# Two transformer layers on one core: another table of steps for the second layer

**Profile.** The page is one execution under the profiler, slowest core; times in us unless marked ns, Lnnn a source line. Parts: engine busy times, 40 slices in busy tenths (PEclk is TensorE's granted clock), DMA queues, the critical chain, the costliest instruction groups (busy, mean ns, idle before and its releaser), DMA issues.

```text
span 1696.9 us, 42089 instructions
## 1 busy us (share of the span) xinstructions
PE 1487.6 (88%) x16234; PEld 605.4 (36%) x16234; DVE 1367.7 (81%) x2493; ACT 1250.4 (74%) x2502; POOL 1036.8 (61%) x1369
## 2 busy tenths in 40 slices
PE   3779999999989999889889898999899988999895
PEld 2544444444444444432222232323232323232331
DVE  2177777788877778888799999989999899889891
ACT  1237777777777777776788888887888887888784
POOL 2346777777777777753555665566556655566555
PEclk9879999999999999998999999999999999999998
DMA  8323322332222323242222213322231222222200
GB/s 289 63 58 69 80 77 77 77 77 79 77 77 77 78 77 77 77 88 56 42 65 69 60 44 64 65 58 52 56 66 58 52 58 64 58 51 52 64 14 20
DMA packets 133159, 116.96 MB, mean 69 GB/s; under 512 B 16856, under 2 KB 125664, under 8 KB 132960
## 3 DMA queue, kind: packets, MB, share of 16 engines
q1 hardware_dynamic: 126272, 100.64, 24.8%
q0 software_dynamic: 4096, 8.40, 1.5%
q10 hardware_dynamic: 2592, 5.24, 0.9%
HBM read 79.63 MB, written 33.55 MB: 67 GB/s over the span
## 4 chain that ended last, share of the span: by engine, by line
PE 42%; ACT 16%; DVE 16%; POOL 14%; issue 6%; DMA 4%; SPq 2%; POOLq 0%; ACTq 0%; DVEq 0%
PE pv_acc L656 12%; ACT probs L979 10%; PE scores_transposed L672 9%; PE scores_transposed L594 8%; DVE maxs L1189 4%; POOL turn L1285 4%; PE scores_for_max L693 3%; DMA stacks<-parts_scratch 2%; PE scores_for_max L594 2%; POOL probs L1374 2%; DVE maxs L1192 2%; DVE big L1178 2%; DVE maxs L1216 2%; PE scores_transposed L765 2%; POOL msp L1359 1%
## 5 line engine op out<-in xcount | busy, mean ns | idle before, releaser
L979 ACT ACTIVATE probs<-scores_transposed 128x512 f32<-128x512 f32 x1664 | 903.7, 602 | 167.0 <-PE scores_transposed L672 154.0
L672 PE MATMUL scores_transposed<-stacks 62*128 62x512 bf16 (+3 forms) x2048 | 563.2, 343 | 51.0 <-ACT probs L979 24.5
L1374 POOL TENSOR_TENSOR probs<-probs,near_bias 128x512 f32<-128x512 f32 x256 | 329.8, 1291 | 340.1 <-ACT probs L979 337.8
L656 PE MATMUL pv_acc<-probs,vals 128*32 128x512 f32 (+3 forms) x4096 | 464.7, 525 | 6.3 <-POOL probs L1348 6.3
L1189 DVE TENSOR_REDUCE maxs<-scores_for_max 128x2 f32<-128x1024 f32 x325 | 390.3, 1219 | 58.4 <-PE scores_for_max L693 57.1
L672 PEld LDWEIGHTS scores_transposed<-stacks 62*128 62x128 bf16 x2048 | 155.7, 94 | 595.6 <-ACT probs L979 272.2
L693 PE MATMUL scores_for_max<-stacks 60*128 60x512 bf16 x1024 | 323.4, 386 | 35.6 <-DVE maxs L1189 28.4
L1192 DVE TENSOR_REDUCE maxs<-scores_for_max 128x1 f32<-128x512 f32 x374 | 244.6, 681 | 19.8 <-PE scores_for_max L693 17.5
L697 PE MATMUL scores_for_max<-stacks 60*128 60x512 bf16 (+3 forms) x1024 | 234.8, 305 | 8.9 <-DVE maxs L1220 3.9
L1220 DVE TENSOR_REDUCE maxs<-scores_for_max 128x1 f32<-128x512 f32 x256 | 174.8, 683 | 83.5 <-PE scores_for_max L709 83.4
L1348 POOL TENSOR_SCALAR_AFFINE_SELECT probs<-probs 128x512 f32<-128x512 f32 x256 | 160.9, 641 | 42.0 <-ACT probs L979 41.4
(11 more groups left out here) (135 smaller groups left out, 2035.0 us busy)
## 6 DMA issues: line engine op xcount, KB each, us to landing
stacks<-parts_scratch SPq DMA_DIRECT2D x768, 64.0 KB
parts_scratch<-parts SPq DMA_DIRECT2D x64, 384.0 KB, 2.6
x_tile<-in_L_attn_x_dram SPq DMA_DIRECT2D x16, 256.0 KB, 3.0
probs<-in_fc_B_dram ACTq DMA_DIRECT2D x1, 4096.0 KB, 21.4
stage_a<-in_fc_A_T_dram SPq DMA_DIRECT2D x1, 4096.0 KB, 16.6
stacks<-mT SPq DMA_DIRECT2D x256, 4.0 KB
x_res<-in_L_attn_x_dram SPq DMA_DIRECT2D x16, 256.0 KB, 3.4
x_tile<-x_between_layers SPq DMA_DIRECT2D x16, 256.0 KB
```

The source lines that it names most:

```text
L656: last = mm(acc[VW * j:VW * j + VW, q0:T], columns[:, first:first + VW], probs[:, row, column:column + width], start=(kt == 0 and pu % PAI ...
L672: last = mm(st[:, bank, column:column + T - q0], ks[p][rows, h, P * kt:P * kt + P], qs[p][rows, h, q0:T], start=True, stop=True)
L979: fn(probs[:, row, :], st[:, B.use(("st", u, number)).bank, :], ACT.Exp, scale=SCALE).then_inc(s["exp_done"], 1)
L1374: g.tensor_tensor(diag, diag, near_bias[:, kt, :].unsqueeze(1).broadcast_to([P, G, P]), ALU.mult).then_inc(s["emul_pool"], 1)
```

**Timings so far.**

| | before |
|---|---|
| median of 3 runs | 1690.92 us (1688.02 to 1692.27) |
| the profiled execution: its own time | 1698.63 us |
| its span in the trace | 1696.9 us |
| granted TensorE clock, mean | 0.979 |
| busy: PE / DVE / ACT / POOL | 1487.6 / 1367.7 / 1250.4 / 1036.8 us |
| the chain that ended last, by engine | PE 42%, ACT 16%, DVE 16%, POOL 14%, issue 6%, DMA 4% |

**Task.**

```python
xn = _layernorm(x)
qkv = xn @ w_qkv                                   # 16 heads of 8
attn = softmax(q @ k.T * scale + phi_bias(L))      # 512 x 512 per head
att  = (attn @ v) @ w_proj + b_proj
W1 = sum_k w1[k] * fc1_A[k] @ fc1_B[k]             # softmax-weighted, composed once
W2 = sum_k w2[k] * fc2_A[k] @ fc2_B[k]
x  = x + att + gelu(xn @ W1) @ W2
```

**Change tried.** Entries of the two tables for layer 1 (the second layer) take other values. No operation is added or removed.

```diff
 WORK_USES, layer 1:
-    1: {"H0": (3, 0, 1), "MT0": (0, 0, 0), "H1": (9, 0, 1), "H2": (16, 0, 1), "MT1": (19, 0, 0),
-        "OA": (18, 0, -1), "XT": (21, 0, 2), "AT": (23, 0, -1), "H3": (27, 0, 1), "PR": (30, 0, -1),
+    1: {"H0": (1, 1, 1), "MT0": (5, 0, 0), "H1": (9, 0, 1), "H2": (16, 0, 1), "MT1": (17, 0, 0),
+        "OA": (20, 0, -1), "XT": (21, 0, 2), "AT": (25, 0, -1), "H3": (28, 0, 1), "PR": (30, 0, -1),
         "VP": (31, 0, 1), "QT": (34, 1, 2), "MT2": (40, 0, 0), "KT": (44, 1, 2), "OB": (48, 0, 0),
-        "Y0": (53, 1, 1), "Y1": (57, 0, 1), "MT3": (59, 0, 1), "Y2": (61, 0, 1), "Y3": (63, 0, 1)},
+        "Y0": (52, 0, 1), "Y1": (57, 0, 1), "MT3": (59, 0, 1), "Y2": (61, 0, 1), "Y3": (62, 0, 1)},
 OTHER_WORK, layer 1:
-    1: {"LN": (0, 2), "NORM": (15, 2), "BESIDE": (24, -1), "STORE": (32, -1), "POW": (0, 2),
-        "SECOND_Q": (36, 2), "THIRD_Q": (36, 2), "SECOND_K": (46, 2), "THIRD_K": (54, 2)},
+    1: {"LN": (0, 2), "NORM": (17, 2), "BESIDE": (23, -1), "STORE": (39, -1), "POW": (1, 2),
+        "SECOND_Q": (36, 2), "THIRD_Q": (37, 2), "SECOND_K": (46, 2), "THIRD_K": (47, 2)},
```

**Predicted.** No engine alone was taken to set the second layer's pace: three take turns through small PSUM rings, so only stalls move. Terms -10 + 6 - 5 + 4 = -5 us gave 1686 us, range 1670 to 1703.

**Outcome.** Faster: a run takes 0.98% less time than it did.

| | before | after |
|---|---|---|
| median of 9 runs | 1692.27 us (1688.02 to 1699.95) | 1674.83 us (1671.91 to 1683.88) |
| ratio of the times | | 0.9902, 95% interval 0.9880 to 0.9923 |
| span of the profiled execution | 1696.9 us | 1677.4 us |
| VectorE busy over the span | 1367.7 us | 1342.3 us |
| one turn of the second layer | 56.21 us | 54.37 us |

The account below looks back on a forecast made before the run.

Parts of the forecast that it names:

- TensorE's wait in slot 0 for GpSimd's split of the maxima goes when MT0 moves, 0.65 us per turn: Second layer: MT0 in slot 0 held TensorE 8.5 us; in slot 5 that goes, about 10 us over 16 batches.
- MT1 in slot 17 gives 0.4 us back: Second layer: MT1 moved from 19 to 17 makes TensorE wait for GpSimd's split, 0.4 us per batch, 6 us.
- GpSimd's stores and third parts are spread, 5 us: Slots 37 to 47 instead of 32 to 38: a third of the PV product's 12.5 us wait goes, 5 us.
- Bunching VectorE's steps (normalization and OA in the slots of gelu steps) costs 4 us: Second layer: both fall in gelu slots, adding 4 us; TensorE already waited 24.5 us for the maxima.
- paired maxima: VectorE's maxima pair only where two banks are neighbours; five steps still enter that ring per batch, so about as many pairs.
- the slower outcome: Bunched VectorE steps and MT1 empty PSUM rings once per batch, 1 us beyond MT0's gain: about 1704 us; slower: chance 0.30.

**Why the prediction was right in direction and too small.**

The main cause of the measured 17 us (1692.27 to 1674.83) was not in the prediction: VectorE's steps between SBUF operands had been running into GpSimd's steps on SBUF and stood until those ended, and three new entries (H0, the normalization NORM, and GpSimd's additions BESIDE) part them. VectorE's busy time fell from 1367.7 to 1342.3 us. With these three entries alone the turn of the second layer (its work for one batch) went from 56.21 to 55.15 us, where the whole change gives 54.37, and the kernel took 0.992 of its time. The second cause is the placing of two transposes of the row maxima, MT0 and MT1: moved alone they gave a turn of 55.60 us, and with the three entries 54.46 us. The five together are 95% of the gain per turn.

Point by point:

- *TensorE's wait in slot 0 for GpSimd's split of the maxima goes when MT0 moves, 0.65 us per turn.* The mechanism held: with MT0 moved alone, that wait, 8.5 us between 900 and 1600 us, was gone. But the turn fell by 0.37 us only. TensorE's products then waited 2.1 us in the same stretch for the stacks of the next batch, for 0.9 before. That is 0.1 us per turn; the rest of the shortfall of 0.28 us is not explained.
- *MT1 in slot 17 gives 0.4 us back.* Moved alone it lengthened the turn by 0.28 us, and the wait for the split grew from 8.5 to 14.5 us, so this was near. But the prediction added the two, and they do not add: together they saved 0.61 us per turn, with a wait for the split of 9.6 us. Why is open. Half of the loads of the next batch's stacks are issued behind MT1, and TensorE waited for such loads with MT0 moved alone and not with both moved; but that wait was 0.17 us per turn, and the pair beats the sum of its parts by 0.52.
- *GpSimd's stores and third parts are spread, 5 us.* TensorE's wait for GpSimd before the PV product fell from 12.5 to 10.1 us between 900 and 1600 us, by a fifth and not a third, and it was 10.2 with the five entries alone, the stores where they had been. All nine entries other than the five, the stores among them, are worth 0.09 us per turn when the five are in place, about 1 us over twelve turns. This term was too large. Nor were both third parts crowded at slots 32 to 38: that of the keys moved from slot 54 to 47.
- *Bunching VectorE's steps (normalization and OA in the slots of gelu steps) costs 4 us.* This is the step that failed, and in its sign. TensorE's wait for the maxima, which was to grow, fell from 24.5 to 6.5 us between 900 and 1600 us; it was 13.1 with the normalization moved together with H0 and BESIDE, and 8.2 with the other eleven entries, OA among them. The prediction took VectorE's steps as of fixed length and only counted how they crowd. Their length depends on what GpSimd does meanwhile. The 1.54 us that it read for the normalization had a GpSimd multiplication beside it; in its new slot the four parts take 1.11. The second gelu step of H0 took about 1.6 us and not 0.68, and ScalarE stood 13.5 us of the 700 for it. With that step and the tanh before it moved by one slot, and TensorE's order left alone, that wait was gone and the turn 0.63 us shorter. TensorE's wait for the maxima stayed at 25.2 us in that kernel, so the fall of that wait is not the measure of the gain.

The paired maxima stayed as forecast (233 and 243 between 900 and 1550 us, about 20 per turn in both), and the slower outcome, rings emptied once per batch, did not come; its 1 us per batch over 16 batches gives about 1707 us and not 1704.

That the sign came out right was in part luck. Per turn, MT0 and MT1 were forecast at -0.25 us and gave -0.61; the stores were forecast at -0.3 and are part of the -0.09 of nine entries. These errors roughly cancelled. The largest part, -0.84 to -1.06 us from the three entries, stood in the sum as a cost of 0.25, and the range of 1670 to 1703 us was wide enough to hold it. The trace of before had it: a mean of 917 ns for a gelu step that took 0.67 to 0.69 us wherever no long GpSimd step ran beside it.

Not settled:

- The gain of 0.63 us from H0's last two steps can come from the shorter step or from its earlier slot. Before, the step without its stretch would have ended at 1251.06 us in one turn, as ScalarE came free at 1251.10; in the earlier slot it ends 1.17 us before ScalarE is ready, more than the stretch of 0.97. Either would have ended that wait.
- How the rest of the three entries' 1.06 us divides between the normalization and H0's earlier place on TensorE is not shown.
- BESIDE alone took 8.0 us out of VectorE's busy time and 0.64 us out of the first gelu step of H3, yet gave nothing (a turn of 56.17 us); once MT0 and MT1 had moved it gave 0.56 us. So VectorE's time as such is not the price of a stretch. With BESIDE alone TensorE's products waited 3.1 us for the stack loads, for 0.9 before, and not at all with MT0 and MT1 moved. That fits the load as a second limit, but 2.2 us of 700 is 0.2 us per turn, and the load's time was not changed by itself.

**What to carry to other kernels.**

Before moving a step to another slot, compare its longest duration with its median and do not go by the mean: the VectorE steps on SBUF operands that took up to 2.7 times their median here had a GpSimd step beside them, and moving the last two steps of H0 by one slot saved as much per turn (0.63 us) as moving two transposes (0.61). A stretch counts only where something waits for its end: one that was shortened by 0.64 us gave nothing until two other steps had moved, so entries have to be tried together as well as alone. When totals scatter by 10 us, the length of one repeated turn read from a single trace tells half a microsecond apart; a tenth is within its own spread.

**What was not expected of the hardware.**

VectorE's gelu steps, with two operands in SBUF, were held until GpSimd's step had ended (1.82 us for 0.68 beside an addition of 1.28 us, ending 0.55 us after it) and not slowed in proportion. When VectorE started first, by 0.03 us, it kept its 0.68 and GpSimd took 1.79 for 1.27. The normalization, which reads one tensor and two columns of scalars, was held too: 0.77 us for 0.33 in the part that met GpSimd's multiplication. Steps with an operand in PSUM did not show it: the 64 subtractions of PSUM and SBUF at L1165 took 677 to 693 ns before, and the 325 paired maxima 1207 to 1228.
